# Row sums of the softmax: GpSimd adds probability blocks in pairs, and TensorE multiplies the sums by ones

## The diff under test

GpSimd adds blocks of a query tile two by two into one of four slots (`psum`, in SBUF): 16 pairs in a unit. The four query tiles with an odd number of blocks keep their diagonal block alone, with its own product with ones. For a pair, one product with ones is taken of the sum, in the step after that of the values' products. The emptying of a bank waits for the pairs' products, and is done a step later, as are what follows it (inversion, normalising, the upper half of the split). ScalarE also waits, before it writes over a slot of `p32`, until GpSimd has read it.

```diff
--- before.py
+++ after.py
@@ -480,7 +480,9 @@
 NQ = BB // QB
 NQUADS = UNITS * NQ
 MAX_LEAD = NQ + 2
-RING, ST_RING, M_RING = 2 * QB, 3, 3
+RING, ST_RING, M_RING, SUM_RING = 2 * QB, 3, 3, 4
+
+UNIT_PAIRS = [(s, s + 1) for l in range(UT) for s in range(l * (l + 1) // 2 + (l + 1) % 2, (l + 1) * (l + 2) // 2, 2)]
 
 
 def base(l):
@@ -506,6 +508,23 @@
     if not 0 <= g < NQUADS:
         return []
     return [(g * QB + i, g // NQ, g % NQ * QB + i) for i in range(QB)]
+
+
+def pairs_in(g):
+
+    n = len(UNIT_PAIRS)
+    return [(u * n + i, u, a, b) for _, u, s in blocks_of(g) for i, (a, b) in enumerate(UNIT_PAIRS) if b == s]
+
+
+def pairs_begun(G):
+
+    u, s = divmod(G, BB)
+    return u * len(UNIT_PAIRS) + sum(a <= s for a, _ in UNIT_PAIRS)
+
+
+def alone(s):
+
+    return all(s not in p for p in UNIT_PAIRS)
 
 
 def unit_maxed(g):
@@ -533,6 +552,7 @@
         cu = work[:, 0:2 * T].rearrange("p (b n) -> p b n", b=2)
         den = work[:, 2 * T:3 * T]
         rden = work[:, 3 * T:4 * T]
+        psum = work[:, 4 * T:4 * T + SUM_RING * QW].rearrange("p (r n) -> p r n", r=SUM_RING)
         ST = [ps(f"st{i}", [P, QW], F32) for i in range(ST_RING)]
         M = [ps(f"m{i}", [P, QW], F32) for i in range(M_RING)]
         AV = [ps(f"av{i}", [P, 2, 2, P], F32) for i in range(2)]
@@ -541,11 +561,12 @@
         m_mm, m_red, m_all, maug_hi, maug_ok = (sem(n) for n in ("m_mm", "m_red", "m_all", "maug_hi", "maug_ok"))
         rows_t, rows_out, rows_in = sem("rows_t"), sem("rows_out"), sem("rows_in")
         st_done, exp_done, mask_done, av_done = (sem(n) for n in ("st_done", "exp_done", "mask_done", "av_done"))
+        sum_ok, den_done = sem("sum_ok"), sem("den_done")
         cu_ok, den_ok = sem("cu_ok"), sem("den_ok")
         d_flat, d_inv, d_dram, d_in = sem("d_flat"), sem("d_inv"), sem("d_dram"), sem("d_in")
         norm_ok, c_hi, c_lo = sem("norm_ok"), sem("c_hi"), sem("c_lo")
         block = ctx.enter_context(nc.Block())
-        FIRST, LAST = -MAX_LEAD, NQUADS + 1
+        FIRST, LAST = -MAX_LEAD, NQUADS + 2
 
         def context_of(u, half):
             return K.ctxT[:, half, u // 2, u % 2 * T:(u % 2 + 1) * T]
@@ -639,7 +660,7 @@
             def weigh(G, u, s):
                 l = tile_of(s)
                 bank = u * 4 + l // 2
-                first, final = s == base(l) and l % 2 == 0, s == base(l + 1) - 1 and l % 2 == 1
+                first = s == base(l) and l % 2 == 0
                 pe.wait_ge(exp_done, G + 1)
                 if s == base(l):
                     pe.wait_ge(mask_done, u * UT + l + 1)
@@ -647,13 +668,23 @@
                     wait(pe, den_ok, bank - 1)
                 kt = u % 2 * UT + key_tile(s)
                 v = K.vals[:, kt, u // 2 * DH:(u // 2 + 1) * DH]
-                for x, lhs in ((0, v), (1, ones[:])):
+                for x, lhs in ((0, v), (1, ones[:]))[0:2 if alone(s) else 1]:
                     for h in range(GQ):
                         last = nc.tensor.matmul(AV[bank % 2][h * DH:(h + 1) * DH, x, l % 2, :], lhs,
                                                 p32[:, G % RING, h * P:(h + 1) * P],
-                                                start=(first and x == 0), stop=(final and x == 1),
-                                                skip_group_check=True)
+                                                start=(first and x == 0), stop=False, skip_group_check=True)
                 last.then_inc(av_done, 1)
+
+            def weigh_pair(n, u, a, b):
+                l = tile_of(b)
+                bank = u * 4 + l // 2
+                final = b == base(l + 1) - 1 and l % 2 == 1
+                pe.wait_ge(sum_ok, n + 1)
+                for h in range(GQ):
+                    last = nc.tensor.matmul(AV[bank % 2][h * DH:(h + 1) * DH, 1, l % 2, :], ones[:],
+                                            psum[:, n % SUM_RING, h * P:(h + 1) * P],
+                                            start=False, stop=final, skip_group_check=True)
+                last.then_inc(den_done, 1)
 
             def rows(u, G):
 
@@ -670,6 +701,8 @@
                         scores(*st[i])
                     if m:
                         scores_for_max(*m[i])
+                for b in pairs_in(g - 2):
+                    weigh_pair(*b)
                 for b in av:
                     weigh(*b)
                 if maxed is not None:
@@ -687,6 +720,8 @@
             def exps(G, u, s):
                 act.wait_ge(st_done, G + 1)
                 wait(act, av_done, G - RING + 1)
+                if G >= RING:
+                    wait(act, sum_ok, pairs_begun(G - RING))
                 nc.scalar.activation(p32[:, G % RING, :], ST[G % ST_RING][:], ACT.Exp,
                                      scale=K.k_score[:, u // 4:u // 4 + 1]).then_inc(exp_done, 1)
 
@@ -699,8 +734,8 @@
             def empty(u, a):
 
                 bank = u * 4 + a
-                act.wait_ge(av_done, u * BB + base(2 * a + 2))
-                wait(act, norm_ok, u - 1)
+                act.wait_ge(den_done, u * len(UNIT_PAIRS) + sum(b < base(2 * a + 2) for _, b in UNIT_PAIRS))
+                wait(act, c_lo, u - 1)
                 nc.scalar.activation(cu[:, u % 2, a * 2 * P:(a + 1) * 2 * P],
                                      AV[bank % 2][:, 0, :, :].rearrange("p t n -> p (t n)"), ACT.Copy).then_inc(cu_ok, 1)
                 wait(act, d_flat, u * 64)
@@ -716,13 +751,13 @@
                 maxed = unit_maxed(g - 1)
                 for b in st[0:HB]:
                     exps(*b)
-                for u, a in bank_ended(g - 1):
+                for u, a in bank_ended(g - 2):
                     empty(u, a)
                 if maxed is not None:
                     rows(maxed, min((g + MAX_LEAD) * QB + HB, UNITS * BB))
                 for b in st[HB:QB]:
                     exps(*b)
-                u, q = divmod(g - 4, NQ)
+                u, q = divmod(g - 5, NQ)
                 if q == 0 and 0 < u <= UNITS:
                     high(u - 1)
 
@@ -758,7 +793,7 @@
                 m = blocks_of(g + MAX_LEAD)
                 for b in m[0:HB]:
                     block_max(*b)
-                u, q = divmod(g - 2, NQ)
+                u, q = divmod(g - 3, NQ)
                 if q == 0 and 0 < u <= UNITS:
                     invert(u - 1)
                 for b in m[HB:QB]:
@@ -780,6 +815,15 @@
                 nc.gpsimd.affine_select(out=d, in_=d, compare_op=ALU.is_ge, fill=0.0, base=0,
                                         pattern=[[0, GQ], [1, P]], channel_multiplier=-1).then_inc(mask_done, 1)
 
+            def add(n, u, a, b):
+                G = u * BB + b
+                pool.wait_ge(exp_done, G + 1)
+                if a == base(tile_of(a)):
+                    pool.wait_ge(mask_done, u * UT + tile_of(a) + 1)
+                wait(pool, den_done, n - SUM_RING + 1)
+                nc.gpsimd.tensor_tensor(psum[:, n % SUM_RING, :], p32[:, (G + a - b) % RING, :], p32[:, G % RING, :], ALU.add)\
+                    .then_inc(sum_ok, 1)
+
             def normalise(u):
                 pool.wait_ge(d_in, (u + 1) * 64)
                 pool.wait_ge(cu_ok, (u + 1) * 4)
@@ -794,7 +838,10 @@
                 for G, u, s in blocks_of(g):
                     if s == base(tile_of(s)):
                         mask(G, u, s)
-                u, q = divmod(g - 3, NQ)
+                    for pair in pairs_in(g):
+                        if pair[3] == s:
+                            add(*pair)
+                u, q = divmod(g - 4, NQ)
                 if q == 0 and 0 < u <= UNITS:
                     normalise(u - 1)
                 if q == 2 and 0 < u <= UNITS:
```

## What the kernel has to compute

```python
scores = jnp.einsum('bhgtd,bhkd->bhgtk', qg, k) / math.sqrt(DH)
scores = jnp.where(causal[None, None, None], scores, jnp.finfo(jnp.float32).min)
attn = softmax(scores, axis=-1)
ctx = jnp.einsum('bhgtk,bhkd->bhgtd', attn, v)
out = ctx.reshape(b, t, E) @ Wo.T
...
x = x + layernorm(attention(layernorm(x)))
x = x + layernorm(ffn(layernorm(x)))      # ffn: down(silu(gate(x)) * up(x)), weights unpacked from 4 bits
```

## Where the time went without the edit

| | before |
|---|---|
| time, median of 3 | 2652.82 us (2649.82 to 2653.9) |
| profiled execution, its own time | 2658.78 us |
| span of the profile | 2656.8 us |
| TensorE busy | 2443.0 us, 92% |
| VectorE busy | 1385.9 us, 52% |
| ScalarE busy | 755.8 us, 28% |
| GpSimd busy | 304.5 us, 11% |
| mean granted clock of TensorE | 0.968 |

### One profiled run, no edit

How to read it: one execution, slowest core, us unless ns; L and a number is a source line. 1 busy time by engine, 2 the same in 40 slices (tenths; PEclk the granted TensorE clock), 3 DMA queues, 4 the chain that set the end, 5 groups by cost and what they waited for, 6 DMA issues and landing times.

```text
span 2656.8 us, 50441 instructions
## 1 busy us (share of the span) xinstructions
PE 2443.0 (92%) x21072; PEld 1328.5 (50%) x21072; DVE 1385.9 (52%) x2125; ACT 755.8 (28%) x1231; POOL 304.5 (11%) x242
## 2 busy tenths in 40 slices
PE   6599969999999969969999999999999999999994
PEld 3254537777777734434444444444444444444451
DVE  5444266666666617765535353535353535353538
ACT  2211106777777751212111111111112011201012
POOL 1432322222222220000000000000000000000005
PEclk9799969999999989989999999999999999999998
DMA  4322131121112112223202020303030303020107
GB/s 158 104 92 74 32 109 50 50 50 44 47 36 50 35 34 80 95 87 72 48 24 56 16 57 14 71 0 71 0 71 0 71 0 71 0 65 8 29 16 237
DMA packets 72262, 147.81 MB, mean 56 GB/s; under 512 B 14305, under 2 KB 37601, under 8 KB 69185
## 3 DMA queue, kind: packets, MB, share of 16 engines
q1 hardware_dynamic: 72096, 145.40, 19.7%
HBM read 117.32 MB, written 27.53 MB: 55 GB/s over the span
## 4 chain that ended last, share of the span: by engine, by line
PE 46%; DMA 3%; DVE 3%; issue 1%; SPq 1%; ACT 0%; POOLq 0%; POOL 0%; DVEq 0%
PE d_u L1155 17%; PE d_g L1155 17%; PE d_d L1166 12%; DMA d_gsz<-in_gu_sz 3%; DVE d_y L1250 1%; SPq L1041 1%; DVE d_wf L1207 0%; DVE d_st L1282 0%; DVE d_wf L1210 0%; DVE d_st L1288 0%; ACT d_sil L1101 0%; DVE d_nib L1197 0%; DMA d_gsz<-x_rows 0%; DVE d_mv L1295 0%; DVE d_wgu L1219 0%
## 5 line engine op out<-in xcount | busy, mean ns | idle before, releaser
L1166 PE MATMUL d_d<-d_wd,d_hT 128*128 128x512 f16 (+1 forms) x2112 | 472.4, 385 | 53.2 <-DVE d_y L1250 49.0
L1155 PE MATMUL d_g<-xT,d_wgu 128*128 128x512 f16 (+1 forms) x2112 | 487.0, 380 | 13.4 <-DVE d_wgu L1219 13.4
L1155 PE MATMUL d_u<-xT,d_wgu 128*128 128x512 f16 (+1 forms) x2112 | 484.6, 379 | 0.1
L738 DVE TENSOR_REDUCE b_mpart<-b_m 128x4 f32<-128x512 f32 x576 | 356.6, 685 | 185.9 <-PE b_m L634 185.8
L690 ACT ACTIVATE b_p<-b_st,k_score 128x512 f32<-128x512 f32 x576 | 348.7, 697 | 88.1 <-PE b_st L621 87.3
L1166 PEld LDWEIGHTS d_d<-d_wd,d_hT 128*128 128x128 f16 (+1 forms) x2112 | 206.5, 99 | 317.3 <-DVE d_y L1250 40.8
L1155 PEld LDWEIGHTS d_g<-xT,d_wgu 128*128 128x128 f16 (+1 forms) x2112 | 211.9, 100 | 259.4 <-DVE d_wgu L1219 13.7
L1234 DVE SCALAR_TENSOR_TENSOR d_h<-d_sil,k_h,d_u 128x512 f32<-128x512 f32 (+1 forms) x88 | 65.8, 747 | 517.6 <-ACT d_sil L1101 517.6
L1155 PEld LDWEIGHTS d_u<-xT,d_wgu 128*128 128x128 f16 (+1 forms) x2112 | 211.5, 100 | 245.0 <-DVE d_wgu L1219 0.6
L1250 DVE TENSOR_TENSOR d_y<-d_y,d_d 128x1024 f32<-128x1024 f32 x160 | 195.1, 1219 | 93.5 <-PE d_d L1166 89.8
L652 PE MATMUL b_av<-b_p,vals 128*32 128x128 f32 x4608 | 233.7, 275 | 0.0
(11 more groups left out here) (128 smaller groups left out, 1876.4 us busy)
## 6 DMA issues: line engine op xcount, KB each, us to landing
d_gsz<-in_gu_sz SPq DMA_DIRECT2D x80, 256.0 KB, 5.5
b_qst<-q_rows SPq DMA_DIRECT2D x48, 256.0 KB, 4.6
d_dsz<-in_down_sz SPq DMA_DIRECT2D x43, 256.0 KB, 10.1
d_gq<-in_gu_q SPq DMA_DIRECT2D x20, 512.0 KB, 3.8
a_xin<-in_x SPq DMA_DIRECT2D x16, 512.0 KB, 5.9
q_rows<-a_rhl SPq DMA_DIRECT2D x64, 128.0 KB
xT<-den_rows SPq DMA_DIRECT2D x64, 128.0 KB, 2.7
c_xin<-in_x SPq DMA_DIRECT2D x16, 512.0 KB, 4.0
```

Source lines behind the costliest of these rows:

```text
L738: nc.vector.tensor_reduce(mpart[:, :, l, s - base(l)], M[G % M_RING][:].rearrange("p (h c) -> p h c", h=GQ), AX.X, ALU.max).then_inc(m_red, 1)
L1155: last = nc.tensor.matmul(out_bank[0:w, :], wgu[c][:, a, kc, m, 0:w], K.xT[:, x, kc, b * 512:(b + 1) * 512], start=(kc == 0 and a == x), s ...
L1166: last = nc.tensor.matmul(D[t % 2][:, h * 512:(h + 1) * 512], hT[0:w, a, c, t * P:(t + 1) * P], wd[0:w, b, c, h * 512:(h + 1) * 512], star ...
```

## A guess before measuring

The prediction took TensorE to bound the attention (488.2 us busy of 494). Removed products, stalls and a longer tail summed as -55 + 50 + 3, about no change: 2649 us, between 2620 and 2678.

## On the chip

About level: a run takes 0.49% more time than it did.

| | before | changed |
|---|---|---|
| time, median of 7 | 2652.82 us (2649.59 to 2657.05) | 2666.16 us (2661.99 to 2669.0) |
| ratio to before, 95% interval | | 1.0049 [1.0037, 1.0061] |
| profiled execution, its own time | 2658.78 us | 2665.33 us |
| span of the profile | 2656.8 us | 2663.3 us |
| TensorE busy | 2443.0 us | 2400.6 us |

The change makes the kernel 13.3 us slower. The forecast was no change, at 2649 us. The direction is clear of the noise of these runs, the size less so: in the two later sets of runs the kernel before took 2658.86 and 2657.63 us, and the changed kernel was not run again beside them.

A forecast was written before the change was run, and what follows sets the result against it.

The forecast's parts named there:

- What the removed products are worth: TensorE, attention: 16 of 36 products with ones go per unit, 0.215 us each, 3.4 us a unit, 55 us in all.
- That GpSimd has room on average: GpSimd queue: with 16 adds of 1.19 us, its work is 28.6 us in a unit that would last 31.9.
- Where the stalls are: TensorE waits for masks behind adds: twice a unit in three-pair batches, and at block 10 of the next unit.
- late banks: PSUM banks in the attention: a bank's late emptying may add 0.3 us.
- The cost of the stalls in the sum: TensorE, attention: stalls of 3 to 4 us a unit, 48 to 60 us in all, entered as 50.
- the two short stalls: TensorE at the mask behind a three-pair batch's second add, which waits for a slot: about 0.8 us, twice a unit.
- the long one: TensorE at the mask of block 10 of the next unit, after 19 us of gapless GpSimd queue: 1.5 to 2.5 us.
- The sum again: Whole kernel: -55 for products, +50 for stalls, +3 for the tail, about no change.
- The other way that was named: GpSimd queue: gaps between instructions lengthen it by 1 us a unit and more; 2672 us; slower had chance 0.37.
- the main forecast: Whole kernel: stalls at masks take back the products' saving, about no change, 2649 us; same had chance 0.20.
- The tail: End of the attention: the longer tail costs 3 us.

## Review

### Why the prediction was wrong

The main cause of the outcome: TensorE does save the 16 products with ones a unit (3.4 us), but waits as long (1.06, 1.65 and 1.23 us, 3.9 us a unit) for three masks that GpSimd does too late, because they stand in its in-order queue behind adds. With the masks of each batch of six blocks put ahead of its adds, and nothing else changed, the kernel took 2615.65 us, 0.9838 [0.9820, 0.9856] of before, where the change as made is 1.0049 [1.0037, 1.0061].

- **What the removed products are worth: right, as far as shown.** The prediction took 0.215 us for eight instructions from their pitch in the timeline, not from their duration of 273 ns each (their records overlap), and 256 times that, 55 us. With the adds left out, and so without true denominators, the kernel took 53.9 us less than before. That figure also holds a gain of some 6 us at the row maxima and a cost of some 8 at the banks, both below; without them it would be about 56, as an estimate.
- **That GpSimd has room on average: right.** The adds are 1.27 us each (1.19 was estimated as half of the 2.37 us of twice the width) and follow each other every 1.24 us, so a unit's work is 29.4 us, not 28.6. With eight slots for the sums all of it is done in a unit of 34.01 us, and in 32.64 us when one add is moved out of VectorE's way, without a stall at a mask.
- **Where the stalls are: right.** The prediction put one at block 10 and two at the mask behind the second add of a batch with three pairs, which are those of blocks 21 and 28; the trace has its three long stalls there. It also said that a PSUM bank, which the change empties a step later, may add 0.3 us. Block 3, the first of a bank, starts 0.20 us late; its bank and its mask both came free just before. With the masks out of the way, in four other kernels, late banks cost about 0.5 us a unit.
- **The cost of the stalls in the sum: the step that failed.** The prediction put 50 us of stalls into its sum, and they measured 66: 1.06, 1.65, 1.23 and 0.20 us, 4.1 a unit in 16 units. The terms were better than the sum made of them: 0.8 us twice, 1.5 to 2.5 and 0.3 are 3.4 to 4.4 us a unit, 54 to 70 us, not the 48 to 60 that it states (and 16 times the 4 us that it gives as the upper end is 64, not 60). Their middle, 62, would have given 10 us slower, 2663 us. What was mis-sized among the terms are the two short stalls, 0.8 us each: they were 1.06 and 1.23, 0.7 us a unit more, and were made up in part by the long one, which came out in the low half of its range. The short ones are a chain from TensorE to GpSimd and back (a pair's product frees a slot, add, mask, product): 1.24 + 0.63 us and a hand-over at each end, less what TensorE has to do meanwhile. How the prediction came to 0.8 it does not show.
- **The sum again.** With 66 for 50 it is -55 + 66 + 3, 14 us slower, and 8 with the gain at the row maxima, which it had not. The attention of the two traces differs by 8.9 us, the medians by 13.3. (As written, -55 + 50 + 3 would be 2651 us, not 2649.)
- **The other way that was named: its direction came, not its mechanism.** The prediction said that gaps in GpSimd's queue, 1 us a unit and more, would make the kernel slower, at 2672 us. It ended at 2666. But the queue from the add of blocks 26 and 27 to the mask of block 10 took 19.6 us where 19 had been worked out, and the stall behind it, 1.65 us, lies within the 1.5 to 2.5 of the main forecast. That the measured time lies near this figure is in good part luck.
- **The tail: about right.** 3 us were given for it. In the trace the attention's end costs nearly 4 us, of which 3.0 are TensorE's last three products, each waiting for an add.
- **A small gain that was not seen.** Before the change TensorE waited once a unit at the transpose of the row maxima, about 0.5 us, since VectorE's write of the maxima in fp16 took 1.16 us while GpSimd normalised; in the changed kernel the same write takes 0.18 us and some 0.4 us of the wait is gone. TensorE's weight loads wait more often for VectorE's reductions (50 times before, 74 after, over the same 444 us); what that costs was not measured.

Three points stay open: 4 us of the 13.3 are not located, because single profiled executions differ by as much; in the run with masks ahead the unit is still 0.3 us longer than without adds, which was not followed up; and no run emptied the banks a step earlier, so the 0.5 us a unit of the banks is read from traces and not tested.

### What to carry to other kernels

Before work goes to an engine with much idle time, write down its queue with the items that others wait for, and put those ahead of the new work: here the place of eight masks among sixteen adds decided between 1.6% faster and 0.5% slower. A ring of slots that the consumer frees makes a two-way chain; count it from the consumer's product to the producer's next result, hand-overs included, and give it the slots that take it off the path. When the costs are nearly as large as the gain, add up their terms once more before the forecast, and put the middle of their range into the sum, not its favourable end. And when a large wait hides a smaller one, as the masks hid the late banks, removing it brings out the other: look for that one before the gain is forecast.

### What the runs showed of the hardware

GpSimd can hold VectorE up for as long as one of its instructions runs. With eight slots, VectorE's two instructions of 32 columns took 0.64 and 1.22 us instead of 0.18 and 0.19 and ended 0.05 us after GpSimd's adds; a kernel that holds the add back until they are done had them at 0.18 and 0.19 us and was at 0.9827 of before instead of 0.9884. The kernel before has the same, with GpSimd's multiplication of the unit:

```profile
633.14 2.37 POOL L786 TENSOR_TENSOR xT<-xT 128x1024 f32<-128x1024 f32 x1
...
634.39 1.16 DVE L747 TENSOR_SCALAR b_maug<-b_negm 128x32 f16<-128x32 f32 x1
635.58 0.19 DVE L749 SCALAR_TENSOR_TENSOR b_maug<-b_negm,b_maug 128x32 f16<-128x32 f32 x1
```

GpSimd ends at 635.51, VectorE at 635.55. That VectorE holds up GpSimd was not seen. VectorE's reductions from PSUM are not touched: 685 ns before, at 27% of GpSimd, and 685 ns after, at 79%. The Trainium skill, page "SBUF — State Buffer", section "Who interferes with whom", says that the two engines share a pair of ports as an exclusive lock for a whole instruction, wanted on VectorE's side by a `tensor_scalar` in a two-port mode and by an instruction with two SBUF inputs, and on this chip never by `tensor_reduce`. The traces agree: the reductions stay at 685 ns, and the two that are held up are a `tensor_scalar` and an instruction with two SBUF inputs. In which mode the `tensor_scalar` ran, no run here shows.

GpSimd's cost for two fp32 inputs and an fp32 output is 1.27 us for 512 columns and 2.36 for 1024, so by the line through them 2.1 ns a column and some 0.18 us fixed. The Trainium skill, page "GPSIMD Engine Reference", section "3.1 Elementwise — side-by-side cycle accounting", gives 4497 ns for an fp32 add of 2048 columns. No run here has that width; the line through the two rows here gives 4.54 us as an estimate, 1% above it.
